# Audio tower, Mamba rounds and attention/MoE tail: halves on VectorE, ScalarE writes into PSUM, a new order of the round, a rebuilt tail

**Profiler page.** One profiled execution on the slowest core, in us unless ns is written; L12 is line 12 of the kernel. 1 busy time (PEld: TensorE's weight loads), 2 busy tenths in 40 slices (PEclk: granted clock), 3 DMA queues, 4 the chain that ended last, 5 costly groups with the idle time before them and its releaser, 6 DMA issues.

```text
span 3368.8 us, 37131 instructions
## 1 busy us (share of the span) xinstructions
PE 2901.0 (86%) x8904; PEld 1496.9 (44%) x8904; DVE 2715.1 (81%) x2808; ACT 1940.8 (58%) x3598; POOL 1999.1 (59%) x916
## 2 busy tenths in 40 slices
PE   4888658999999999999999999999999986888775
PEld 2566423443444334444434444443444433777654
DVE  3655649999999999999999999999999994445456
ACT  2545446667676767666676767676666763444322
POOL 0000008888888787878888887878788882000121
PEclk8877679999999999999999999999999997777688
DMA  9000003333333333333333333333333332000012
GB/s 278 0 0 0 27 26 79 79 80 78 93 72 90 73 84 76 95 81 78 80 79 94 70 91 72 84 85 87 83 77 82 80 80 98 4 7 6 7 40 67
DMA packets 130535, 232.61 MB, mean 69 GB/s; under 512 B 16931, under 2 KB 121368, under 8 KB 129763
## 3 DMA queue, kind: packets, MB, share of 16 engines
q10 hardware_dynamic: 105600, 180.95, 22.3%
q1 hardware_dynamic: 22038, 46.21, 4.4%
q0 software_dynamic: 2752, 4.04, 0.4%
HBM read 202.18 MB, written 29.46 MB: 69 GB/s over the span
## 4 chain that ended last, share of the span: by engine, by line
DVE 30%; PE 29%; POOL 15%; ACT 12%; issue 9%; DMA 3%; ACTq 1%; DVEq 1%; POOLq 0%; SPq 0%
DVE arena L2005 14%; POOL arena L1667 13%; DVE ps L1994 9%; PE ps L942 5%; DMA arena<-bc_rows 2%; PE ps L1102 2%; PE ps L906 2%; PE ps L1090 2%; ACT L1514 1%; POOL arena L1647 1%; ACT L1476 1%; PE ps L1173 1%; PE ps L787 1%; PE ps L779 1%; ACT arena L1380 1%
## 5 line engine op out<-in xcount | busy, mean ns | idle before, releaser
L1667 POOL TENSOR_TENSOR arena<-arena 128x968 f32<-128x968 f32 x640 | 1572.4, 2485 | 144.3 <-DVE arena L2005 134.7
L2005 DVE TENSOR_TENSOR_SCAN arena<-arena,ps 128x968 f32<-128x968 f32 x560 | 1215.0, 2170 | 80.0 <-POOL arena L1667 33.1
L942 PE MATMUL ps<-arena,ident 128*128 128x484 f32 x2560 | 1142.4, 571 | 43.1 <-POOL arena L1667 43.0
L1443 ACT ACTIVATE arena<-arena,nega 128x480 f32<-128x480 f32 x1280 | 809.1, 686 | 372.4 <-DVE arena L2005 146.8
L942 PEld LDWEIGHTS ps<-arena,ident 128*128 128x128 f32 x2560 | 477.9, 190 | 535.0 <-issue 459.0
L1994 DVE TENSOR_TENSOR ps<-arena,ps 128x968 f32<-128x968 f32 x560 | 654.8, 1169 | 36.1 <-PE ps L933 19.4
L898 PE MATMUL ps<-arena,wk 128*128 128x484 f32 x640 | 289.8, 575 | 5.8 <-ACT arena L1366 5.8
L1688 POOL DMA_INDIRECT s_rows<-arena x32 | 34.3, 1072 | 367.4 <-DVE arena L2182 360.1
L933 PE MATMUL ps<-arena,sel 128*128 128x484 bf16 x560 | 208.2, 372 | 50.7 <-DVE ps L1994 46.7
L1641 POOL TENSOR_TENSOR arena<-arena 128x484 f32<-128x484 f32 x40 | 44.3, 1108 | 315.3 <-ACT arena L1393 315.3
L1626 POOL PARTITION_ALL_REDUCE arena<-arena x1 | 0.4, 380 | 389.0 <-DVE arena L1930 389.0
(11 more groups left out here) (327 smaller groups left out, 4185.9 us busy)
## 6 DMA issues: line engine op xcount, KB each, us to landing
arena<-bc_rows ACTq DMA_DIRECT2D x720, 242.0 KB, 3.3
s_rows<-xs SPq DMA_DIRECT2D x1, 17424.0 KB, 48.5
arena<-w_dram SPq DMA_DIRECT2D x2, 2048.0 KB, 10.4
wp<-layers_dram SPq DMA_DIRECT2D x5, 518.0 KB, 3.7
wo<-layers_dram SPq DMA_DIRECT2D x5, 514.5 KB, 4.6
wk_rows<-arena SPq DMA_DIRECT2D x10, 256.0 KB, 2.0
wk<-wk_rows SPq DMA_DIRECT2D x5, 512.0 KB, 4.5
arena<-moe_rows_dram SPq DMA_DIRECT2D x1, 2560.0 KB, 18.3
```

The lines of the kernel that those rows point to most:

```text
L942: mm = nc.tensor.matmul(bank(Y + i), ident[:], gq[:, n % DB, i, :], start=(n == 0), stop=False)
L1443: a = nc.scalar.activation(dA[:, n % DB, i, :].rearrange("p (b t) -> p b t", b=GB)[:, :, 1:T], dt[:, par, i, :].rearrange("p (b t) -> p b ...
L1667: nc.gpsimd.tensor_tensor(gq[:, n % DB, :, :], hs[:, n % DB, :, :], cb[:, n % DB:n % DB + 1, :].to_broadcast([P, 2, N]), ALU.mult)\
L2005: nc.vector.tensor_tensor_scan(hs[:, n % DB, :, :].rearrange("p i t -> p (i t)"), dA[:, n % DB, :, :].rearrange("p i t -> p (i t)"), pdb.r ...
```

**Starting point.**

- time, median of three: 3376.67 us
- profiled execution: 3370.6 us, span 3368.8 us
- TensorE products: 2901.0 us busy, 86%
- VectorE: 2715.1 us busy, 81%
- GpSimd: 1999.1 us busy, 59%
- ScalarE: 1940.8 us busy, 58%
- chain of waits, by engine: VectorE 30%, TensorE 29%, GpSimd 15%, ScalarE 12%
- mean granted TensorE clock: 0.924 of full speed

**Reference program.**

```python
def _mamba(x, ...):                       # once in each of 5 layers
    xin, z = jnp.split(x @ in_w.T, 2, axis=-1)
    xc = jax.nn.silu(conv_b + sum(conv_w[:, k] * xp[:, k:k + Ls, :] for k in range(4)))
    dt = jax.nn.softplus(dtr @ dtproj_w.T + dtproj_b)
    dA = jnp.exp(dt[..., None] * A)                       # 16 states
    dBx = dt[..., None] * Bs[:, :, None, :] * xc[..., None]
    h = dA_t * h + dBx_t                                  # over time
    y = einsum('bds,bs->bd', h, C_t) + D_skip * xc
    return (y * jax.nn.silu(z)) @ out_w.T
for d in range(5):
    x = _mamba(_ln(x, ...)) + x
    h = gelu(_ln(x, ...) @ mlp_w1.T + mlp_b1)
    x = h @ mlp_w2.T + mlp_b2 + x
# tail
attn = softmax(q k^T / sqrt(16)) per head, 8 heads; sa = (attn v) @ Wo + bo
x = layernorm(x + sa, g1, beta1); idx = argmax(x @ Wg + bg)
out = layernorm(x + expert_idx(x), g2, beta2)
```

**Patch.** In the Mamba rounds the product u x B and the scan each run as two instructions of 484 columns, one for each half of the channels, with a count for each half; the two states whose product comes from GpSimd keep one scan of 968 columns. The D term, the residual ahead of the output projection and the residual ahead of the second MLP product are no longer products with a diagonal or an identity on TensorE: ScalarE writes them into PSUM, and the products add to them. SLOT has new places.

In the tail the key is masked by heads on ScalarE (four writes) in place of the query on VectorE (eight), and a unit's four score products become one with 484 columns; the scale of the scores moves into the query, so the small bias step after the maximum goes. The context comes out with channels on partitions, and the reciprocal sums are spread, transposed and multiplied in. The norms subtract the mean by a product with a centring matrix. The setup runs ahead of the attention, a half has 18 slots and not 17, and the last norm works on pairs of groups with all four loads issued at once and its rows scaled by ScalarE.

```diff
-            sp.dma_start(nega[:], layers_d[:, :, LW["A_log"][0]:LW["A_log"][1]].rearrange("l p c -> p l c"))\
+            sp.dma_start(nega[:, :, 0:2 * STATES], layers_d[:, :, LW["A_log"][0]:LW["A_log"][1]].rearrange("l p c -> p l c"))\
                 .then_inc(late_in.sem, 16)
+            for i in range(2):
+                diag = bass.AP(layers_d.tensor, layers_d.offset + LW["D_skip"][0] + P * i,
+                               [[LW_ALL + 1, P], [P * LW_ALL, LAYERS], [1, 1]])
...
-        SLOT = dict(conv=(0, 0.5, 6.0), gates=7.5, in_z=7.5, xproj=8.5, rows=9.0, rest=7, mid=9.5, low=8, dtproj=9.5,
-                    softplus=(9.5, 10.0, 10.5), dt=12.5, u=12, ahead_c=12.5, ahead_sq=13.0, ahead_v=13.0,
-                    ahead_rs=13.0, ahead_xh=14.5, ahead_xn=15.0, ahead_conv=15.5, y=3, out=3.0, x=4, c=3.5, sq=4.5,
-                    v=5.0, rs=7.0, xh=6.5, mlp1=(7.5, 8), mlp2=10.0, x2=13.0)
+        SLOT = dict(x_in=1.5, skip=3.0, conv=(0, 1.5, 5.5), gates=8.0, in_z=7.5, xproj=8.5, rows=9.0, rest=9,
+                    mid=11.0, low=10, dtproj=9.5, softplus=(9.5, 10.0, 10.5), dt=12.5, u=11, ahead_c=12.5,
+                    ahead_sq=12.0, ahead_v=13.0, ahead_rs=12.5, ahead_xh=14.5, ahead_xn=14.5, ahead_conv=15.5, y=3,
+                    out=3.0, x=4.0, c=4.0, sq=4.5, v=4.5, rs=7.0, xh=7.5, mlp1=(7.5, 8), mlp2=12.5, x2=11.5)
...
-        HALF = 17
+        HALF = 18
...
+            for p in range(PAIRS):
+                sp.dma_start(rg[p].rearrange("p (g b) c -> p g (b c)", g=2),
+                             r_rows[2 * p * N:2 * p * N + 2 * N, :].rearrange("(g t b) c -> t g (b c)", g=2, b=GB))\
+                    .then_inc(row_in[p].sem, 16)
...
                 for i in range(2):
-                    mm = nc.tensor.matmul(bank(Y + i), ident[:], gq[:, n % DB, i, :], start=(n == 0), stop=False)
+                    mm = nc.tensor.matmul(bank(Y + i), ident[:], gq[:, n % DB, i, :], start=False,
+                                          stop=(n == STATES - 1), skip_group_check=True)
                 mm.then_inc(s_sum.sem, 1)
-            def scan_skip(j, par):
...
-                for i in range(2):
-                    mm = nc.tensor.matmul(bank(Y + i), ow("D_skip", P * i, P), xc[:, par, i, :], start=False, stop=True)
...
-                nc.tensor.matmul(bank(LP), ident[:], xgroup(j), start=True, stop=False)
...
-                nc.tensor.matmul(bank(LP), ident[:], resid[:], start=True, stop=False)
...
-                    for i in range(UH):
-                        mm = nc.tensor.matmul(ps[0:T, (A, B_)[k % 2], T * i:T * i + T],
-                                              qm[l][:, UH * (k % 2) + i, T * b:T * b + T], kh[l][:, T * b:T * b + T],
-                                              start=True, stop=True)
+                    nc.tensor.matmul(ps[0:T, (A, B_)[k % 2], 0:UH * T].rearrange("p (i t) -> p i t", i=UH),
+                                     qh[l][lo:lo + P // 2, T * b:T * b + T], km[l][lo:lo + P // 2, :, T * b:T * b + T],
+                                     start=True, stop=True).then_inc(mine.sem, 1)
...
+            def scan_skip(j, par):
...
+                    a = nc.scalar.activation(bank(Y + i), xc[:, par, i, :], ACT.Identity, scale=scale)
+                a.then_inc(s_skip.sem, 1)
+            def post_x_in(j):
+                act.wait_ge(o_x2.sem, o_x2.at(j - 1))
+                nc.scalar.activation(bank(LP), xgroup(j), ACT.Identity).then_inc(o_x.sem, 1)
+            def post_r_in(j):
+                act.wait_ge(o_gl.sem, o_gl.at(j, 1))
+                nc.scalar.copy(bank(LP), resid[:]).then_inc(o_gl.sem, 1)
...
-                nc.vector.tensor_tensor(db.rearrange("p (i t) -> p i t", i=2), u[:, par, :, :],
-                                        ps[:, BB:BB + 1, 0:N].to_broadcast([P, 2, N]), ALU.mult)\
-                    .then_inc(s_db.sem, 1)
+                for i in range(2):
...
+                    dve.wait_ge(s_h.sem, s_h.at(j, 2 * n - 1 + i))
+                    nc.vector.tensor_tensor(bank(DBP + i), u[:, par, i, :], bank(BB), ALU.mult).then_inc(s_db.sem, 1)
...
-                nc.vector.tensor_tensor_scan(hs[:, n % DB, :, :].rearrange("p i t -> p (i t)"),
-                                             dA[:, n % DB, :, :].rearrange("p i t -> p (i t)"),
-                                             pdb.rearrange("p i t -> p (i t)") if n in PSET else db,
-                                             0.0, ALU.mult, ALU.add).then_inc(s_h.sem, 1)
...
+                    for i in range(2):
+                        dve.wait_ge(s_db.sem, s_db.at(j, 2 * ORD[n] + 1 + i))
+                        nc.vector.tensor_tensor_scan(hs[:, n % DB, i, :], dA[:, n % DB, i, :], bank(DBP + i),
+                                                     0.0, ALU.mult, ALU.add).then_inc(s_h.sem, 1)
...
                 if s == AT["qkv"]:
-                    dve.wait_ge(act_.sem, act_.at(q, "q"))
-                    for hd in range(HEADS):
-                        a = nc.vector.tensor_scalar(qm[l][:, hd, :], qh[l][:],
-                                                    selcol[:, 2 * STATES + hd:2 * STATES + hd + 1], None, ALU.mult)
...
-                    own(f"max{k}")
-                    nc.vector.tensor_scalar(mmax[l][:, k % 2, :], mmax[l][:, k % 2, :], DH ** -0.5, None, ALU.mult)\
-                        .then_inc(mine.sem, 1)
```

More of the change, by code:

```diff
@@ L506, in audio_tower @@
         eb = last("eb", [P, EXPERTS, HID + P])
-        xe, qh, kh, vh, mp_, mpT, mctx, ctxT, r1, x1, cn, rs, xrow = ([last(f"{n}{k}", shape) for k in range(LANES)]
-            for n, shape in (("xe", [P, N]), ("qh", [P, N]), ("kh", [P, N]), ("vh", [T, GB, P]),
-                             ("mp", [T, 2, UH, T]), ("mpT", [T, 2, UH, T]), ("mctx", [T, GB, P]), ("ctxT", [P, N]),
+        xe, qh, kh, vm, mp_, mpT, ctxT, r1, x1, cn, rs, xrow = ([last(f"{n}{k}", shape) for k in range(LANES)]
+            for n, shape in (("xe", [P, N]), ("qh", [P, N]), ("kh", [P, N]), ("vm", [T, GB * HEADS // 2, 4, DH]),
+                             ("mp", [T, 2, UH, T]), ("mpT", [T, 2, UH, T]), ("ctxT", [P, N]),
                              ("r1", [P, N]), ("x1", [P, N]), ("cn", [P, N]), ("rs", [P, N]),
                              ("xrow", [T, GB, ROW_W])))
-        qm0 = last("qm0", [P, HEADS * N])
-        qm = [qm0.rearrange("p (h n) -> p h n", h=HEADS), xs]
+        km0 = last("km0", [P, HEADS * N])
+        km = [km0[:, UH * N * k:UH * N * k + UH * N].rearrange("p (i n) -> p i n", i=UH) for k in range(LANES)]
+        rv = kh
+        par4 = last("par4", [P, UH])
+        bk4 = last("bk4", [P, UH])
+        rE = [a.rearrange("p b w -> p (b w)")[:, 0:GB * P] for a in xrow]
+        bo2 = last("bo2", [P, 1])
+        bq4 = last("bq4", [P, 1])
         mmax, msum, lg, eq, rk = ([last(f"{n}{k}", shape) for k in range(LANES)]
@@ L524, in audio_tower @@
         idf = last("idf", [T, G * GB])
+        idg = last("idg", [T, G])
         ids = last("ids", [T, G, GB], U32)
@@ L536, in audio_tower @@
         RR = 4
-        hb, gh, ghT = (qm0[:, 2 * HID * k:2 * HID * k + 2 * HID].rearrange("p (k n) -> p k n", k=2) for k in range(3))
-        rr = qm0[:, 6 * HID:6 * HID + RR * P].rearrange("p (k n) -> p k n", k=RR)
-        xT = qm0[:, 6 * HID + RR * P:6 * HID + RR * P + 2 * P].rearrange("p (k n) -> p k n", k=2)
+        hb, gh, ghT = (km0[:, 2 * HID * k:2 * HID * k + 2 * HID].rearrange("p (k n) -> p k n", k=2) for k in range(3))
+        rr = km0[:, 6 * HID:6 * HID + RR * P].rearrange("p (k n) -> p k n", k=RR)
+        xT = km0[:, 6 * HID + RR * P:6 * HID + RR * P + 2 * P].rearrange("p (k n) -> p k n", k=2)
         xb = qh[0][:, 0:3 * P].rearrange("p (k n) -> p k n", k=3)
[L543 to L548, removed]
+        PAIRS = G // 2
+        xs_flat = xs[:].rearrange("p g n -> p (g n)")
+        rg = [a[0:T, at:at + 2 * GB * P].rearrange("p (b c) -> p b c", c=P)
+              for a, at in ((xs_flat, 0), (xs_flat, 2 * GB * P), (xs_flat, 4 * GB * P), (km0, 0))]
+        cst = last("cst", [T, 2, 2 * GB, 6])
+        cmv = last("cmv", [T, 2, 2 * GB, 2])
+        cd = last("cd", [T, 2, 2 * GB])
+        crs = last("crs", [T, 2, 2 * GB])
+        cnb = last("cnb", [T, 2, 2 * GB])
         moe_w_in = count("moe_w_in", 16)
         t_set = count("t_set")
+        t_zero = count("t_zero")
         t_col = count("t_col")
-        HALF = 17
+        HALF = 18
         SLOTS = 2 * HALF
-        AT = dict(mean=0, var=2, qkv=4, scores=6, probs=8, context=10, ctx_t=25, sa=26, post_mean=27, post_var=29,
-                  logits=31, rank=33)
+        AT = dict(mean=0, var=1, qkv=3, scores=5, probs=7, context=10, rinv=22, ctx=25, sa=25, post_mean=27,
+                  post_var=29, logits=31, rank=32)
         CTX, QA, QB, RB = (0, 4), (1, 5), (2, 6), (3, 7)
@@ L574, in at, with order_of @@
                 return q * self.per + self.place[name]
-        def order_of(head, units, tail):
+        def order_of(head, units, tail, between=None):
```

(127 more changed lines are left out.)

214 lines of the change are left out of this document (111 added, 103 removed).

**After the run.** New time over old: 0.9475, so faster.

The changed kernel takes 3205.19 us (median of four, 3188.34 to 3208.18) beside 3377.02 us: a ratio of 0.9475, 95% interval 0.9448 to 0.9503. The profiled execution has a span of 3205.9 us, 162.9 us less than before.

| stage | before | after | difference |
|---|---|---|---|
| up to the first Mamba product | 499.6 us | 505.7 us | +6.1 us |
| 40 Mamba rounds | 2328.7 us | 2200.0 us | -128.7 us |
| attention of the tail | 369.8 us | 328.6 us | -41.2 us |
| table and expert tiles | 134.5 us | 134.8 us | +0.3 us |
| last norm | 36.2 us | 36.9 us | +0.7 us |

The account below looks back on a forecast made before the run. It took VectorE, busy 377 of 400 us, to limit the Mamba rounds. 115 us less 10 us for the order gave 105 us there, plus 60 us from the tail: 165 us, so 3210 us, from 3120 to 3300 us.

Parts of the forecast that it names:

- That VectorE limits the rounds: Mamba rounds: VectorE is the limit, busy 377 of 400 us, ahead of TensorE with 370 and GpSimd with 333.
- That a state would take 3.27 us in halves in place of 3.50 us: Mamba rounds: two half products at 0.55 us and two half scans take 3.27 us a state, not 3.50 us.
- That this saving, 2.9 us a round, lies wholly on the path: 115 us: Mamba rounds: 0.2 us less for each of 14 states, 2.9 us a round, about 115 us over 40 rounds.
- That the new order would cost 10 us: Mamba rounds: the new order can open or close a stall; 10 us taken off the gain, leaving 105 us.
- That moving the D term and the residuals off TensorE would bring little time: Mamba rounds: TensorE loses three residual and skip terms, giving slack and little time; ScalarE has room for four writes.
- Tail, attention: 50 us: Tail's attention: masks, bias step and centring leave VectorE's chain, about 6 of some 43 us a group, 50 us in all.
- the one wide score product saves little: Tail's attention: one bank-wide product takes about as long as eight short ones, 1.64 against 1.63 us; little expected.
- Tail, last norm: 10 us: Last norm: 10 us more gained with its loads issued at once.
- The strongest way to the other side: Mamba rounds: halves don't overlap, rounds grow 56 us, order stalls as much, tail gain halves it: about 3430 us; slower 0.05.

**Why the time was forecast right, and for reasons that were half wrong.**

The forecast was 3210 us, with 105 us from the Mamba rounds and 60 us from the tail; the kernel took 3205 us, and the traces show 129 us from the rounds and 41 us from the tail. That the sum held is luck: the rounds gave 24 us more than forecast and the tail 19 us less, and inside the rounds the forecast named the wrong parts.

**The main cause** of the 5.25% is that the 40 Mamba rounds fell from 58.2 to 55.0 us each, by 129 us. Three parts share this, and the new order of the round, in which the other engines are ready more often when VectorE asks, is the largest. The length of the 40 rounds in the trace of each kernel, one trace each:

| kernel | 40 rounds | beside the kernel before |
|---|---|---|
| before | 2328.7 us | |
| halves alone | 2306.5 us | -22.2 us |
| new order alone | 2271.4 us | -57.3 us |
| halves and new order, terms still on TensorE | 2245.5 us | -83.2 us |
| halves and ScalarE's writes, old order | 2302.5 us | -26.2 us |
| new order and ScalarE's writes, whole width, nearly every scan carrying VectorE's own wait | 2255.1 us | -73.6 us |
| new order and ScalarE's writes, whole width, counts by two, no scan carrying a wait | 2370.3 us | +41.6 us |
| all three | 2200.0 us | -128.7 us |

The halves and the order nearly add up: 22 and 57 us, together 83. What needs company is the move of the terms from TensorE to ScalarE: 4 us where the order is the old one, 46 us behind the new order. The measured times agree: halves alone 28 us, new order alone 49 us; out of the changed kernel the order costs 100 us, the moved terms 45 us, and the halves 68 us, or 160 us in the form in which no scan carries a wait. Rounds and times differ by up to 13 us, so the 4 us mean no more than "little". The changed kernel with product and scan exactly as the kernel before has them was not run.

- *That VectorE limits the rounds.* Right: after the change it is busy 393 of 400 us, TensorE 367 and GpSimd 352.
- *That a state would take 3.27 us in halves in place of 3.50 us.* Right where product and scan follow each other directly: 3.24 to 3.25 us in the trace, and neighbours overlap also at half width. But only 8 of the 14 states of a round are of that kind. (From 3.50 to 3.27 us is 0.23 us, which gives 3.2 us a round and 129 us in all; the forecast rounded to 0.2 us and wrote 2.9 and 115 us. That 129 us is also the measured figure for the rounds is chance.)
- *That this saving, 2.9 us a round, lies wholly on the path: 115 us.* This is the step that failed. With the halves alone the kernel gained 28 us. They saved about 2.2 us a round (estimate from the traces), and 1.7 us of it went into waits: VectorE then waited 3.5 us a round, and 1.8 us before, for TensorE's broadcasts of B and its D product, GpSimd and ScalarE. In the changed kernel the halves are worth 68 us, beside whole width with nearly every scan carrying VectorE's own wait. Being the busiest engine at 377 of 400 us did not make VectorE the only limit.
- *That the new order would cost 10 us.* Wrong in sign. It gains 49 us in the old kernel, and without it the changed one is 100 us slower. Alone it cut VectorE's waits for other engines from 12.5 to 6.6 us in 400 us. The traces point to a stall of 6 to 7 us a round in which GpSimd stood for one cast of ScalarE, and VectorE's wait of 1.0 us for GpSimd: both go with the new order. In the changed kernel late broadcasts of B also fall from three to one a round. Fifteen places changed together, and which of them counts was not tried. None of the rows of the forecast could show this; the table of waits of the kernel before could (GpSimd waited 37.4 us for that cast in 400 us).
- *That moving the D term and the residuals off TensorE would bring little time.* Low: with them back on TensorE the changed kernel is 45 us slower. TensorE still has room by its sum (380 of 400 us), but the gate then waits 1.2 us a round for the D product, 47 us in all, and broadcasts come late twice and not once. In the old order the forecast's "little" would have held: the rounds differ by 4 us.
- *Tail, attention: 50 us.* Nearly right, 41 us. As forecast, the one wide score product saves little against the eight it replaces: 1.90 us beside 1.63 us, both at a granted clock of 0.50, and 87.2 beside 92.4 us over the stage. VectorE's work fell by 40 us in the stage, TensorE's products by 17 us and its weight loads by 102 us; which of these brings the 41 us was not tried, so the cause stays open.
- *Tail, last norm: 10 us.* Wrong: nothing (36.2 and 36.9 us). 10 us of VectorE's work went to ScalarE, and VectorE then waited for ScalarE's rows. The loads issued at once are twice as large, and VectorE's first instruction waits for one longer than before (8.08 beside 6.60 us). VectorE's first statistics before, then two of the changed kernel:

```profile
3339.53 0.87 DVE L2253 BATCH_NORM_STATS2 arena<-xs 121x6 f32<-121x128 f32 x4 [6.60 <-DMA xs<-r_rows]
```

```profile
3177.41 1.64 DVE L2333 BATCH_NORM_STATS2 arena<-xs 121x6 f32<-121x128 f32 x8 [8.08 <-DMA xs<-r_rows]
...
3186.24 1.64 DVE L2333 BATCH_NORM_STATS2 arena<-xs 121x6 f32<-121x128 f32 x8 [3.67 <-ACT xs L1684]
```

- *The strongest way to the other side,* neighbours that don't overlap in halves, didn't come: the four instructions of a state are 3.60 us long and take 3.24 us.

**What to carry to other kernels.**

Where one engine is nearly full and others are close behind, price a shorter step on it only together with the waits that it will run into: here the step shrank as computed where product and scan follow each other directly, and with the halves alone some three quarters of what they saved (1.7 of about 2.2 us a round) went into waits for other engines. Look at the table of waits before the steps: the new order, which the forecast counted as a loss, was worth more than the halves. And parts of a change can need each other: the terms moved off TensorE brought 4 us in the old order and 46 us in the new one.

Splitting a dependent pair into two interleaved halves hides an engine's wait for itself, at the price of longer instructions in sum (3.60 us for four, 3.34 us for two). Before doing so, see in the trace whether the instructions carry their own engine's wait; where it stood ahead in an instruction of its own, a gap of 0.03 us became 0.19 to 0.22 us. In the kernel before 35 of 97 scans had it so, and at 0.16 us each that is an estimated 0.8 us a round, or 32 us; a run that mends this alone was not made. Work moved from a busy engine to another one saved nothing in the last norm, where the first then waited for the second.

**What the runs showed of the hardware that was not expected.**

VectorE's wait for its own previous instruction costs 0.03 us when the instruction carries it, and 0.19 to 0.22 us when it stands as an instruction of its own ahead. In the kernel before both forms occur: of 97 scans in 400 us, 62 carry the own wait, and of the 35 that don't, 32 start 0.19 us late and 3 later. No VectorE instruction that raises its count by two carries a wait in these traces (80 in the changed kernel, 1200 in the run at whole width with counts by two).

At whole width in the new order, with counts by two and the own wait in front the kernel took 0.9948 of the time before (3.76 us a state), with counts by one and the own wait behind the others 0.9676 (3.40 us a state). The two runs differ in both, and the 92 us between them are not split between count and place. The kernel before counts by one with the own wait in front.

The Trainium skill, "VectorE: DVE Perf Modes", section "Rules for kernel authors", says of chained VectorE instructions to minimise their count, not their semaphores. This case's trace differs: 28 more instructions a round made the kernel faster (without them it is 68 us slower), and whether an instruction carries its wait or not is worth 0.16 us.
